# Who copies the second attention's weighted values out of PSUM: VectorE in place of ScalarE

### What is the reference?

```python
x = x + cross_attention_0(layernorm(x), ctx, ctx, mask)                  # masked, no projections
x = x + bitnet_ffn(layernorm(x), w1, conv_w, conv_b, w2)                 # quantised input, conv, silu, quantised hidden
x = x + cross_attention_1(layernorm(x), ctx, ctx, Wq, bq, Wk, ..., bo)   # the "second attention" here
x = x + moe_ffn(layernorm(x), centroids, Wp, bp, W1, b1, W2, b2)         # 8 experts, top 2 by hyperbolic distance
```

### Which lines change?

For the second attention (index 1) the four copies of a batch leave ACT's program. DVE gets a function of its own for them and runs copy 0 after `quantised_input`, copy 1 after `low_input`, and copies 2 and 3 at the end of the period, behind `first_norm`. In period 1 `sort_choices` now stands behind copy 0. The first attention's copies stay on ACT.

```diff
@@ ACT, period(p) @@
                 if second:
                     for k in range(2, 5):
                         exponential(b, 1, k)
-                    copy_outputs(b, 1, 0)
                     exponential(b, 1, 5)
                     exponential(b, 1, 6)
                 if first:
                     transposed_input(a)
                 if second:
-                    copy_outputs(b, 1, 1)
                     for k in range(7, PAIRS):
                         exponential(b, 1, k)
-                    copy_outputs(b, 1, 2)
...
                 if second:
-                    copy_outputs(b, 1, 3)
                     if first and a + 1 < BATCH:
@@ DVE @@
+            def copy_outputs(b, g):
+
+                wait(dve, pv[1], b, g + 1)
+                nc.vector.tensor_copy(o_t[:, g], bank(4 + g % 2)).then_inc(o_out[1].sem, 1)
@@ DVE, period(p) @@
                 if first:
                     quantised_input(a)
-                    if p == 1:
-                        sort_choices(m)
+                if second:
+                    copy_outputs(b, 0)
+                if p == 1:
+                    sort_choices(m)
+                if first:
                     low_input(a)
+                if second:
+                    copy_outputs(b, 1)
+                if first:
                     bias_keys_values(a)
                     if a + 1 < BATCH:
                         first_norm(a + 1)
+                if second:
+                    copy_outputs(b, 2)
+                    copy_outputs(b, 3)
```

### What does the profiler show before the change?

How to read it: one execution, slowest core, us unless ns; L and a number is a source line. 1 busy time by engine, 2 the same in 40 slices (tenths; PEclk the granted TensorE clock), 3 DMA queues, 4 the chain that set the end, 5 groups by cost and what they waited for, 6 DMA issues and landing times.

```text
span 569.1 us, 9772 instructions
## 1 busy us (share of the span) xinstructions
PE 465.7 (82%) x3471; PEld 270.0 (47%) x3471; DVE 343.3 (60%) x1088; ACT 271.6 (48%) x468; POOL 100.8 (18%) x111
## 2 busy tenths in 40 slices
PE   0789089795899797799797998897679799989997
PEld 0213033332234433234434886246667528867786
DVE  8793876748868888978988336044884314520232
ACT  2246242661473574474476345735252664444341
POOL 5000320003021010344010500170114140004000
PEclk9779669896599999599999799799877979999899
DMA  6680100001000001003000112110011310111000
GB/s 181 216 250 0 53 2 0 1 1 53 1 1 1 1 1 54 0 12 98 1 1 1 38 40 76 28 37 1 20 43 34 106 53 1 39 34 39 1 18 20
DMA packets 31973, 22.14 MB, mean 39 GB/s; under 512 B 5672, under 2 KB 28472, under 8 KB 31928
## 3 DMA queue, kind: packets, MB, share of 16 engines
q1 hardware_dynamic: 29528, 17.90, 10.9%
q0 software_dynamic: 1536, 3.15, 1.9%
q10 hardware_dynamic: 864, 0.47, 0.3%
HBM read 13.98 MB, written 7.54 MB: 38 GB/s over the span
## 4 chain that ended last, share of the span: by engine, by line
PE 56%; DVE 29%; ACT 10%; issue 4%; DMA 1%; ACTq 0%; DVEq 0%
DVE q_feat L1431 8%; PE ps L1851 8%; PE ps L1788 7%; PE ps L1697 5%; ACT probs L827 3%; PE ps L1877 3%; PE ps L1883 3%; PE ps L1775 2%; PE ps L1776 2%; PE ps L1832 2%; PE ps L1835 2%; PE ps L1778 2%; PE ps L1777 2%; PE ps L1829 2%; PE ps L1861 2%
## 5 line engine op out<-in xcount | busy, mean ns | idle before, releaser
L1431 DVE TENSOR_REDUCE q_feat<-ps 128x6 f16<-128x924 f32 (+1 forms) x96 | 94.1, 1016 | 45.9 <-PE ps L1877 33.2
L827 ACT ACTIVATE probs<-ps 128x1024 f32<-128x1024 f32 x80 | 78.1, 1026 | 21.9 <-PE ps L1835 14.3
L1788 PE MATMUL ps<-ew,hidden 128*128 x360 | 52.6, 293 | 0.0
L1877 PE MATMUL ps<-k_blocks,q_hi_t 64*128 64x462 f16 (+1 forms) x192 | 37.8, 395 | 17.6 <-DVE q_feat L1431 12.1
L1775 PE MATMUL ps<-tile_hot,eb_rows 128*128 128x128 f16 x180 | 42.1, 234 | 7.6 <-ACT slot_t L749 7.6
L1788 PEld LDWEIGHTS ps<-ew,hidden 128*128 128x128 f32 x360 | 46.2, 201 | 1.8 <-issue 1.0
L1776 PE MATMUL ps<-slot_t,ew_hi 128*128 128x128 f16 x180 | 42.2, 235 | 0.0
L1777 PE MATMUL ps<-slot_t,ew_hi 128*128 128x128 f16 x180 | 42.1, 234 | 0.0
L1778 PE MATMUL ps<-slot_t,ew_lo 128*128 128x128 f16 x180 | 42.1, 234 | 0.0
L749 ACT ACTIVATE slot_t<-ps 128x256 f16<-128x256 f16 x45 | 17.3, 384 | 51.4 <-PE ps L1762 51.2
L817 ACT ACTIVATE q_op<-ps 128x512 f16<-128x512 f16 x32 | 19.0, 594 | 45.6 <-PE ps L1898 45.6
(11 more groups left out here) (305 smaller groups left out, 893.4 us busy)
## 6 DMA issues: line engine op xcount, KB each, us to landing
slot_rows<-slots_in SPq DMA_DIRECT2D x9, 256.0 KB, 3.4
slots_out<-hidden SPq DMA_DIRECT2D x9, 256.0 KB, 2.3
hidden<-moe_w_dram SPq DMA_DIRECT2D x1, 2048.0 KB, 8.7
slots_in<-slot_rows SPq DMA_DIRECT2D x2, 960.0 KB, 7.5
x_in<-x_dram SPq DMA_DIRECT2D x4, 256.0 KB, 2.8
out_dram<-y_sum SPq DMA_DIRECT2D x4, 256.0 KB, 2.2
slot_rows<-slots_in SPq DMA_DIRECT2D x3, 192.0 KB, 4.2
slots_out<-hidden SPq DMA_DIRECT2D x3, 192.0 KB, 2.1
```

What stands on the lines that cost most here:

```text
L827: nc.scalar.activation(probs[:, slot:slot + 2, :], bank(2 * (k % 2), 2).rearrange("p (c t) -> p c t", c=2), ACT.Exp).then_inc(exped[l].sem, 1)
L1431: nc.vector.tensor_reduce(shift[:, :, h0:h0 + n], scores.rearrange("p s (h k) -> p s h k", k=KEYS), AX_X, ALU.max, negate=True).then_inc(m ...
L1788: mm = nc.tensor.matmul(slot_out_bank(m, k)[:, at:at + D], slot_hidden[:, k % 2, c], ew2_flat[:, c * D:][:, bass.ds(first_of[m, k], D)], s ...
L1877: mm = nc.tensor.matmul(bank(2 * (m % 2) + s)[:, 0:n * KEYS], q_hi_t[rows, t * P:(t + 1) * P], k_blocks[l][rows, h0:h0 + n, :].rearrange(" ...
```

### What were the times without the change?

| | |
|---|---|
| time, median of 3 | 567.69 us (566.56 to 569.32) |
| profiled execution, own time / span | 571.2 us / 569.1 us |
| mean granted clock of PE | 0.889 |
| PE busy | 465.7 us (82%) |
| DVE busy | 343.3 us (60%) |
| ACT busy | 271.6 us (48%) |
| POOL busy | 100.8 us (18%) |
| chain that ended last | PE 56%, DVE 29%, ACT 10%, issue 4%, DMA 1% |
| ACT `copy_outputs`, both attentions (L834) | 32 of 597 ns, 19.1 us |

### What was expected?

The prediction took a chain through TensorE at each period's end, its last transposes needing the fourth copy, as the bound. Terms 1.4 + 2.9 - 0.3 = +4.0 us took 567.7 to 571.7 us, range 568.8 to 574.2.

### Faster or slower?

Slower: a run takes 1.4% more time than it did.

| | before | after |
|---|---|---|
| median | 568.51 us of 4 (566.56 to 571.27) | 577.15 us of 4 (574.00 to 578.78) |
| profiled execution, own time / span | 571.2 / 569.1 us | 574.0 / 571.9 us |
| mean granted clock of the profiled execution | 0.889 | 0.894 |
| ratio after : before | | 1.0142, 95% interval 1.0079 to 1.0205 |

The change makes the kernel slower by 8.6 us (577.15 - 568.51); the interval of the ratio is 4.5 to 11.7 us. The two profiled spans differ by 2.8 us only: the trace of before belongs to the slowest of its four executions, that of after to the fastest. So the profiles show where the program waits longer, and the size has to come from the timings.

What follows compares the result with a forecast made beforehand.

Steps and rivals of the forecast that it cites:

- Period 0, two copies behind the norm: End of period 0: two VectorE copies come between the first norm's end and the normalise, adding +1.4 us.
- Period 1, the sort behind a copy that waits for TensorE, then two copies: End of period 1: copy 0 delays sort and norm, two copies follow, so the last transposes start +2.9 us later.
- Periods 2 and 3: VectorE is free there, so copies cost the same; in period 3 ScalarE loads its next table earlier, -0.3 us.
- The sum, +4.0 us: Whole kernel: 1.4 + 2.9 - 0.3 = +4.0 us, taking 567.7 to 571.7 us.
- The forecast that nothing absorbs the delays: Later chain: no slack absorbs the delays of periods 0 and 1; if slack did, 567.4 us (within 0.5%: chance 0.24).

### Why was the prediction right in direction and wrong in size?

The main cause of the loss is where copies 2 and 3 stand: behind a first norm that nothing of this batch needs, while TensorE's last transposes of the second attention wait for them. With these two copies alone put back on ScalarE the kernel took 568.47 us against 568.08 us of the kernel before on the same chip (ratio 1.0009, 0.9984 to 1.0033); with the whole change it took 577.15 us there.

**Period 0, two copies behind the norm, forecast at +1.4 us: right.** From TensorE's last weighted values to VectorE's first maximum of the next period it took 6.98 to 6.99 us in the traces with the late copies (copies 2 and 3 behind the norm) and 5.73 us without: +1.25 us. Two copies in a row took 1.28 us, not 1.4.

**Period 1, the sort behind a copy that waits for TensorE, then two copies, forecast at +2.9 us: right.** The same stretch took 8.50 us in the trace at full clock and 5.74 us before: +2.76 us. With the sort put back ahead of copy 0 it took 6.99 us.

**Periods 2 and 3, forecast at 0 and -0.3 us: the 0 was right, the -0.3 wrong, and small.** In period 2 TensorE's last transposes start 0.97 us after the start of its last group of weighted values, before and after (366.43 to 367.40, 373.00 to 373.97). In period 3 ScalarE's table came earlier, but TensorE's transposes of the expert rows stand behind its transposes of the copies: from the start of the last group of weighted values to the first expert matmul of period 4 it was 3.55 us before and 3.53 us after (467.40 to 470.95, 470.26 to 473.79).

**The sum, +4.0 us: the step that failed.** It adds up the longer waits and has no term for TensorE's clock, so it puts a fall of the clock at nothing without a reason. The waits do add 4.0 us (1.25 + 2.76); that this meets the forecast sum so closely is partly luck, as 0.3 us too much for the waits stood against a gain of 0.3 us that did not come. But the kernel lost 8.6 us at first and 9.1 us when run again. In an execution of 577.2 us the clock was at half when TensorE came out of its 2.70 us wait at the end of period 1: the transposes took 1.97 us in place of 1.25, and from the last weighted values to the next maximum it took 10.59 us in place of 8.50. Some 18 us into period 1 another short fall cost 1.1 to 1.3 us, in every trace with the late copies, and a fall in period 2 of the execution of 577.2 us cost 1.3 us more. When TensorE repeated finished transposes during the waits of both periods, which leaves the path as long as it was, the kernel took 573.18 us: 4.0 us less, with intervals that do not meet (1.0067 to 1.0132 against 1.0140 to 1.0223). So of the 9.1 us about 4 are the waits themselves and about 5 go with the clock: 4.0 came back with the waits filled, and the short fall inside period 1, some 1.2 us, stayed. The Trainium skill, "TensorE: Matmul & The Clock Gate" (section "Part 1: The HAM clock gate"), says that the window over which TensorE's activity is judged runs free of the kernel, so that the number of matmuls that one kernel runs at half clock varies from run to run. The two traces of the changed kernel do vary so: over 7 us that take in waits of 2.83 and 2.70 us, one has granted clock 1.00 and the other 0.71. That the window's place is the reason, no run here shows.

**The forecast that nothing absorbs the delays: right.** Beside the kernel before, the changed one stood 6.7 us later at the end of period 1 (at full clock, 1.6 us of it from the start-up) and 6.9 us later at its last maximum.

Open: how often the clock falls at the end of period 1 is known from two traces only; of the ten executions of the changed kernel one, traced without that fall, took 574.0 us and nine took 576.2 to 582.0 us, while all six with both waits filled took 572.1 to 574.9 us. With the wait filled in period 1 alone, two of six executions still took 577.7 and 577.9 us at a mean clock of 0.880, and no trace shows where. Why the short fall inside period 1 comes with the late copies was not found. It stands right behind a TensorE wait of 1.45 us that the kernel before has too (1.44 us) without a fall; and it stayed when 1.1 us of period 0's wait was filled, so that idle time in that wait alone does not explain it. A kernel with copies 2 and 3 on VectorE ahead of the norm was not run.

### What carries over to other kernels?

An engine that has room is no place for a copy until its program order is read: a 0.7 us copy behind 7 us of another batch's work costs its reader whatever that work overruns. Where the reader is TensorE, price the new wait by its length, and then give the range room for the clock: here waits that added 4.0 us cost 8.6 to 9.1. If a wait cannot be avoided, repeating harmless work in it can give part back: 4.0 us here.

### What did the runs show of the hardware?

A copy of 128x512 f32 from PSUM took 687 ns on VectorE and 597 ns on ScalarE. The mean granted clock is no measure of time by itself: with copies 2 and 3 back on ScalarE the kernel ran at 0.887 to 0.902 and took 568.47 us, while with the waits filled it ran at 0.888 to 0.899 and took 573.18 us. Part of that difference is the path: the waits add 4.0 us where they are filled, and nothing where the copies are back.

Half clock also need not cost time. During the maxima of period 1 VectorE was busy throughout, and there the kernel with both waits filled (first row) ran 3.3 us at full clock that the one with a single wait filled (second row) ran at half:

```profile
220.80:224.10 3.30, 1.33 (x10) 0.46 (x10) 3.30 (x5) 0.28 (x1) 0.00 (x0) 1.00 0.82 219
221.20:224.50 3.30, 1.98 (x10) 0.62 (x10) 3.30 (x5) 0.00 (x0) 0.00 (x0) 0.50 0.82 221
```

The last twelve maxima of period 1 took 11.06 us from the first start to the last in both traces.
